# Conditioning, sums, scaling and rounding of the conditioned rows one tile less ahead

**Profile.** One profiled execution on the slowest core, in us unless ns is written; L12 is line 12 of the kernel. 1 busy time (PEld: TensorE's weight loads), 2 busy tenths in 40 slices (PEclk: granted clock), 3 DMA queues, 4 the chain that ended last, 5 costly groups with the idle time before them and its releaser, 6 DMA issues.

```text
span 191.4 us, 4158 instructions
## 1 busy us (share of the span) xinstructions
PE 175.6 (92%) x1102; PEld 163.9 (86%) x1102; DVE 162.7 (85%) x389; ACT 134.3 (70%) x268; POOL 102.3 (53%) x303
## 2 busy tenths in 40 slices
PE   7538978699999999999999999999999999999873
PEld 4227956599999999999999999999999999999762
DVE  1036788899999999999999999999999999999981
ACT  3255765667777778887777777777777788887831
POOL 2284687535656666655555555556666665322230
PEclk9955999889999999999999999999999999999998
DMA  6965000211222223222222222212222241112203
GB/s 118 293 227 191 27 27 29 58 57 34 74 69 77 80 82 82 82 82 82 82 82 82 70 73 79 76 42 74 79 82 82 82 140 58 55 58 79 87 0 110
DMA packets 14842, 16.01 MB, mean 84 GB/s; under 512 B 1648, under 2 KB 14192, under 8 KB 14832
## 3 DMA queue, kind: packets, MB, share of 16 engines
q1 hardware_dynamic: 14832, 15.90, 27.7%
HBM read 11.70 MB, written 4.19 MB: 83 GB/s over the span
## 4 chain that ended last, share of the span: by engine, by line
DVE 40%; issue 22%; POOL 19%; PE 5%; ACT 5%; DMA 4%; DVEq 2%; SPq 1%; POOLq 0%; ACTq 0%
DVE g L573 15%; POOL rms L377 8%; DVE gq L630 7%; DVE hb L599 5%; DMA xT<-x_turned 4%; DVE step L616 3%; DVE gw L584 3%; POOL floor L381 3%; POOL sd L379 3%; DVE s L621 3%; POOL inv L371 3%; PE ps_x L429 2%; PE ps_h L414 2%; ACT iqT L524 2%; DVE gq L628 2%
## 5 line engine op out<-in xcount | busy, mean ns | idle before, releaser
L429 PE MATMUL ps_x<-w_hi,xqT 128*128 128x352 f32 x256 | 84.5, 331 | 4.5 <-DVE g L573 3.1
L429 PE MATMUL ps_x<-w_lo,xqT 128*128 128x352 f32 x256 | 83.1, 326 | 0.0
L429 PEld LDWEIGHTS ps_x<-w_hi,xqT 128*128 128x128 f32 x256 | 48.7, 190 | 6.4 <-issue 4.8
L554 ACT ACTIVATE gg<-g 128x704 f32<-128x704 f32 x32 | 25.4, 794 | 37.3 <-DVE g L573 37.3
L429 PEld LDWEIGHTS ps_x<-w_lo,xqT 128*128 128x128 f32 x256 | 48.7, 190 | 0.1
L457 PE MATMUL ps_out<-w_hi,iqT 128*128 128x256 f32 x210 | 47.3, 295 | 0.7 <-ACT iqT L524 0.7
L414 PE MATMUL ps_h<-w2c_sb,zT 128*128 128x256 f32 x128 | 35.8, 405 | 5.2 <-POOL zT L359 5.2
L457 PEld LDWEIGHTS ps_out<-w_hi,iqT 128*128 128x128 f32 x210 | 35.9, 191 | 0.9 <-ACT iqT L524 0.9
L365 POOL TENSOR_TENSOR var<-ss,eps_col 128x1 f32<-128x1 f32 x32 | 6.1, 192 | 49.7 <-ACT gg L554 49.7
L524 ACT ACTIVATE iqT<-ps_turn_g 128x512 fp32r<-128x512 int8 x64 | 30.7, 531 | 2.5 <-PE ps_turn_g L437 2.5
L414 PEld LDWEIGHTS ps_h<-w2c_sb,zT 128*128 128x128 f32 x128 | 24.4, 202 | 8.5 <-POOL zT L359 4.5
(11 more groups left out here) (56 smaller groups left out, 220.3 us busy)
## 6 DMA issues: line engine op xcount, KB each, us to landing
xT<-x_turned SPq DMA_DIRECT2D x32, 128.0 KB, 2.1
x_res<-x SPq DMA_DIRECT2D x32, 128.0 KB, 2.2
out<-y SPq DMA_DIRECT2D x32, 128.0 KB, 1.9
w_raw<-w SPq DMA_DIRECT2D x2, 704.0 KB, 7.8
w_raw<-w SPq DMA_DIRECT2D x1, 896.0 KB, 4.6
normw_rows<-norm_w SPq DMA_DIRECT2D x1, 352.0 KB, 5.6
w2c_sb<-w_cond SPq DMA_DIRECT2D x1, 256.0 KB, 4.9
embed_sb<-embed SPq DMA_DIRECT2D x1, 193.0 KB, 2.4
```

Of the source, the lines that this page charges most:

```text
L429: last = pe.matmul(ps[:, bank, 0:HB], xqT[:, t.j, k, :], w[:, part, k, cols], start=(n == 0), stop=(n == len(parts) - 1))
L554: act.activation(gg[:, t.j, :], g[:, t.j, :], ACT.Square, scale=H ** -0.5, accum_out=ss[:, t.j:t.j + 1]).then_inc(ss_ready, 1)
```

**Timings so far.**

| | before |
|---|---|
| median of 3 runs | 193.49 us (193.1 to 193.91) |
| profiled execution | 193.41 us, its span 191.4 us |
| TensorE (PE) busy | 175.6 us, 92% of the span |
| VectorE (DVE) | 162.7 us, 85% |
| ScalarE (ACT) | 134.3 us, 70% |
| GpSimd (POOL) | 102.3 us, 53% |
| chain that ended last | DVE 40%, issue 22%, POOL 19%, PE 5%, ACT 5%, DMA 4% |
| r, last start | 179.2 us |

**Reference program.**

```python
q_emb = relu(q @ W3 + b3)
v_sum = sum(v, axis=1, keepdims=True)                  # sum over the tokens of a batch
h = relu(((n * v + v_sum) * q_emb[:, None, :]) @ W2 + b2)

def quant(x):
    s = 127.0 / clip(max(abs(x), axis=-1, keepdims=True), 1e-5, None)
    return clip(round(x * s), -128.0, 127.0) / s

x1, x3 = split(quant(h) @ w13.T)
gated = square(relu(x1)) * x3
inner = gated * rsqrt(mean(gated * gated) + 1e-5) * norm_w
out = x + quant(inner) @ w2.T
```

**Patch.** The four distances of the conditioned rows are each one tile smaller; the distance of their transpose, `TURN_AHEAD = 1`, stays. The pipeline starts at step -4 instead of -5. On ScalarE the rounding stands ahead of the copy of the transposed rows in every step, and on VectorE the special places of two token sums around step 0 are folded into one form.

```diff
-SUM_AHEAD = 5
-SCALE_AHEAD = 4
-COND_AHEAD = 3
-ROUND_AHEAD = 2
+SUM_AHEAD = 4
+SCALE_AHEAD = 3
+COND_AHEAD = 2
+ROUND_AHEAD = 1
 TURN_AHEAD = 1
...
-                if s.live and s.ahead(ROUND_AHEAD).live:
+                if s.ahead(ROUND_AHEAD).live:
                     hidden_normed(s.ahead(ROUND_AHEAD))
                 t = s.ahead(TURN_AHEAD)
...
                 if s.first_is(-1):
                     round_up(1, 1)
-                if not s.live and s.ahead(ROUND_AHEAD).live:
-                    hidden_normed(s.ahead(ROUND_AHEAD))
...
                 if s.first_is(-1):
                     split_up(1, 1)
-                    sum_tokens(s.ahead(SUM_AHEAD - 1))
                 t = s.ahead(COND_AHEAD)
...
                 if s.before(-COND_AHEAD):
                     sum_tokens(s.ahead(SUM_AHEAD))
-                if s.first_is(-2):
-                    sum_tokens(s.ahead(SUM_AHEAD - 1))
+                if s.first_is(-2) or s.first_is(-1):
+                    sum_tokens(s.ahead(SUM_AHEAD))
...
                 gate(s)
-                if s.first_is(0):
-                    sum_tokens(s.ahead(SUM_AHEAD - 1))
-                elif s.ahead(SUM_AHEAD).live:
+                if s.ahead(SUM_AHEAD).live:
                     sum_tokens(s.ahead(SUM_AHEAD))
                 weigh(s, t)
...
                 gate_max(s)
-                if s.first_is(0):
-                    sum_tokens(s.ahead(SUM_AHEAD))
                 if t.live:
                     hidden_scale(t)
```

**Outcome.** New time over old: 1.040, so slower.

The changed kernel takes 201.12 us (median of 4 runs, 200.89 to 201.32), the kernel before in the same runs 193.30 us (193.04 to 193.91). The ratio is 1.040, 95% interval 1.037 to 1.043: about 7.8 us slower. The profiled execution has a span of 199.5 us, against 191.4.

A forecast was written before the change was run, and what follows sets the result against it. It took a one-step loop through TensorE and ScalarE, 5.33 to 5.43 us against 5.09, as the bound. About 28 steps add 6.7 to 9.5 us, the fill about 1 us, partly swallowed: 201.8 us, range 197.0 to 206.5.

The forecast's parts named there:

- The loop's length: Per step, transpose through x1, r, rr and hq back to transpose: 1.65, 1.46, 2.07 us plus hand-overs, 5.33 to 5.43 us.
- three hand-overs: Between the TensorE and ScalarE links of each step: together 0.15 to 0.25 us on top of the links.
- The sum over the steps: From tile 3 to 31, about 28 steps of 5.33 to 5.43 against 5.09 us: 6.7 to 9.5 us more.
- The last three steps: At the end: two steps that ran without conditioning become longer, said to be counted already; no size of their own.
- The fill: GpSimd's 1.67 us weight split ahead of inv1 of tile 0 delays the first up product about 1 us, partly swallowed.
- The way to the other side: On ScalarE, hq comes 0.5 us earlier, hiding the loop under 5.09 us: 193.0 us; faster by over 0.5% had chance 0.04.

**Why the prediction was right, and where it was not.**

**The main cause.** The kernel became 4.0% slower because the rounding of a tile's conditioned rows (hq) and their transpose now fall into the same step. ScalarE rounds tile s+1 only behind r and rr of tile s (the ReLU of x1, the first half of the up product, and its square), which need x1 of tile s, which TensorE makes behind the transpose of tile s. So each tile waits for a whole round trip through two engines, 5.33 us, where a step took 5.09 us. Of the 8.1 us by which the profiled span grew, 6.9 lie between tile 3 and tile 31 and 1.4 in the fill ahead of them, less 0.2 behind the last r. The loop was shown three ways. With the rounding moved between r and rr, everything else as changed, the kernel took 194.90 us and the step 5.11. With the kernel before and the rounding alone one tile less ahead it took 200.55 us and the step 5.33. With TensorE's conditioning product moved between transpose and x1, no work added, the step became 6.27 us and the kernel took 228.86, some 2.5 us of it from one step with TensorE at its lower clock.

**The loop's length.** It was forecast as 5.33 to 5.43 us from the lengths of the links in the old trace plus 0.15 to 0.25 us for three hand-overs. It measured 5.33, the lower end. The 0.15 to 0.25 us came from no row: there are only two hand-overs between engines, 0.04 us (x1 to r) and 0.05 us (hq to transpose), and the other 0.06 us is growth of a link, the way from transpose to x1 (1.71 us for 1.65). The links' own lengths could be taken from a trace in which they did not yet form a loop.

**The sum over the steps.** The forecast was 28 steps at 0.24 to 0.34 us, 6.7 to 9.5 us; from tile 3 to tile 31 it was 6.86. That agreement hides two errors that nearly cancel. The last three steps were said to be counted by the loop already, but the sum used 5.09 us for every old step, and those three had taken only 4.80, 4.81 and 4.59: they lost 1.77 us instead of 0.7. And the step from tile 3 to tile 4 became shorter, 5.33 instead of 5.89 us: in the kernel before, VectorE lost 0.88 us more there than in the changed one (the last section has its rows).

**The time itself.** 201.8 us was forecast and 201.12 measured, and this closeness is partly luck. The middle of 6.7 to 9.5 us on top of 193.5 leaves about 0.2 us of 201.8 for the fill; the steps from tile 3 to tile 31 cost 1.2 us less than that middle, and the fill up to tile 3 1.2 us more than 0.2.

**The fill.** It was forecast that the first up product comes about 1 us later, since the weight split and the next tile's scaling now stand ahead of tile 0's scale on GpSimd, and that idle time in the fill partly swallows this. The cause was right: x1 started at 16.75 us instead of 15.33, and with tile 0's scale put first on GpSimd it started at 14.55 and the kernel took 199.57 us. The size and the swallowing were the step that failed. The scale came 2.35 us later, and 0.93 of that was swallowed ahead of x1, where the kernel before had let tile 0's rounded rows wait 1.03 us for their transpose. But the 1.42 us that reached x1 were swallowed nowhere up to tile 3, where the delay was still 1.43 us.

**The way to the other side.** It was that r could start 0.5 us earlier, once x1 allows, and so hide the loop. r did stop being late: it now waits for x1, up to 0.8 us in each step. But the 0.5 us were never among the links: the loop was added up from the end of x1 and the start of r as if they met. It was no way out.

**A reading to be careful with.** A gap that returns in every step is named by the Trainium skill, "Perfetto Trace Analysis", section "Optimization Strategy", as a possible sign of too few buffers for the next tile. Here the gap in front of the transpose's weight load returned in all 23 steps from 45 to 165 us, 9.6 us in all, and no buffer was added to shrink it: with every buffer as it was, a change of order on ScalarE alone took it to 2.6 us in 10 steps, and the step from 5.33 to 5.11 us.

**What to carry to other kernels.**

When a stage is moved closer to its consumer, list what the producer's engine does ahead of it in the same step and what of that depends on the consumer's engine: if the list closes, add up the links from the trace and compare the sum with the step. If it is longer, the order inside the step can be worth more than the distance: here one instruction placed ahead of another gave back about 6 of 7.8 us. Take the difference for each step from that step's own old length, not from that of the middle ones: here the last three were up to 0.5 us shorter.

**What the runs showed of the hardware.**

A dip of TensorE's clock beside a long step need not be the reason for its length. The step from tile 3 to tile 4 (from one start of r to the next) took 5.89 us in the kernel before and 5.33 in the changed one, and only the first had a dip there. Windows of the kernel before (length, busy us and instructions of PE, PEld, DVE, ACT, POOL, granted clock, DMA share, GB/s):

```profile
36.00:38.00 2.00, 2.00 (x9) 1.64 (x8) 1.51 (x5) 1.97 (x5) 1.32 (x6) 0.62 0.37 116
38.00:40.00 2.00, 2.00 (x9) 1.71 (x9) 1.45 (x4) 1.30 (x3) 1.44 (x4) 0.53 0.05 12
```

The clock was 0.62 and 0.53 of full speed, so most of the time at the lower of its two levels (1.2 and 2.4 GHz), after TensorE had worked 1.00 us from 32 to 34 and 0.68 us from 34 to 36. The four conditioning products of that step took 2.00 us, against 1.10 in the changed kernel, where the clock stayed at 1.00 from 30 to 44 us.

But with the rounding alone one tile less ahead, the clock was 1.00 from 30 to 44 us too, and the step from tile 3 to tile 4 took 5.87 us. What the two long steps share stands on VectorE, through which and GpSimd the chain that ended last runs in the kernel before from 36 to 44 us. Its rows there, and then in the changed kernel:

```profile
38.48 0.21 DVE L616 TENSOR_SCALAR step<-gmax,floor 128x1 f32<-128x1 f32 x1 [0.97 <-POOL floor L381]
...
38.92 0.94 DVE L628 TENSOR_SCALAR gq<-gw,s 128x512 int8<-128x512 f32 x1
```

```profile
39.48 0.21 DVE L614 TENSOR_SCALAR step<-gmax,floor 128x1 f32<-128x1 f32 x1 [0.55 <-POOL floor L381]
...
39.93 0.48 DVE L626 TENSOR_SCALAR gq<-gw,s 128x512 int8<-128x512 f32 x1
```

VectorE was idle 0.97 us in front of `step` instead of 0.55, and the first `gq` took 0.94 us instead of 0.48: 0.88 us together. With the rounding alone moved it was 0.96 and 0.94 us. With all four distances smaller and the rounding between r and rr it was 0.55 and 0.48 us, and there the step took 5.00 us, 0.89 less than in the kernel before. So the dip is not needed for the long step, and VectorE's rows account for it. The two kernels with the old distances of sums, scaling and conditioning show the long form, the four with the new ones the short form; which of the distances brings it was not tried by itself.

The dip did cost time where the chain lay on TensorE: in the kernel with the conditioning product between transpose and x1 the clock was 0.50 from about 39 to 46 us, and that step took 8.79 us, where the steps behind it took 6.28 at 1.00. From the transpose to the end of x1 the chain held 6.66 us of TensorE's work in the one and 4.14 in the next.
